# Weight folds in two f16 passes instead of fp32, and another order of the first eleven chunks, in a fused feed-forward, mixing and feed-forward kernel on one core

## The edit

The folds of weight group 3 and the four folds of the down weights take an f16 high half from ScalarE and an f16 low half from VectorE (`bfl_low`, `wdT_lo`), and are done as two f16 matmuls into one bank. The down weights are scaled by `wsc` as they are copied, so this copy waits for the scale. GpSimd makes an f16 copy of the Hadamard matrix and makes the low half of job 1's rows, which VectorE made before. The folds of group 3 come after chunk 4 instead of chunk 3. The loops of ScalarE and VectorE over the first chunks are written out in another order. Semaphores, scratch buffers and the rescaling of constants are left out here.

```diff
@@ -35,6 +35,8 @@
 EPS = 1e-5
 TINY = 1e-30
 NORM_MIN = 1e-18
+ROW_TOP = 2.0 ** 10
+WDT_TOP = 2.0 ** 13
 
 XS = 2.0 ** 10
 WS = 2.0 ** 6
...
@@ -61,6 +63,7 @@
     NB = 3
     HT = TT // 2
     PREP, MIX = 0, 1
+    F16_FOLDS = (3,)
 
 
     MIX_JOB = [3, 4, 5, 6, 7, 8, 9, 10]
...
@@ -459,7 +469,8 @@
                 for kind in (UP, GATE):
                     w_butterfly(pool, q, kind)
 
-
+            pool.wait_ge(had_ready, 1)
+            pool.tensor_scalar(hadh[:, :], had[:, :], 1.0, None, ALU.mult).then_inc(hadh_ready, 1)
             pool.wait_ge(mx_ready, 1)
             pool.wait_ge(wd_scaled[0], 1)
             wd_butterfly(pool, 0, 0, wd_bfl[0])
...
@@ -476,6 +487,8 @@
             pool.wait_ge(mxg_ready, 1)
             pool.tensor_tensor(wdnorm[:, :], mxg[:, 1:2], half[:, :], ALU.pow).then_inc(wdnorm_ready, 1)
 
+            pool.wait_ge(xhl_ready, 3)
+            pool.tensor_tensor(xhl[:, LO], xn[:, PREP], xhl[:, HI], ALU.subtract).then_inc(xhl_ready, 1)
 
             pool.memset(coef[:, :, :, :], 1.0).then_inc(coef_ready, 1)
             pool.wait_ge(dec_in, 16)
...
@@ -586,6 +599,15 @@
             def w_folds(q):
                 if q == 0:
                     pe.wait_ge(had_ready, 1)
+                if q in F16_FOLDS:
+                    pe.wait_ge(hadh_ready, 1)
+                    for kb in range(KB):
+                        pe.wait_ge(bfl_lo, KB * F16_FOLDS.index(q) + kb + 1)
+                        for h in (HI, LO):
+                            mm = pe.matmul(QB[q % 2][kb][:, :], hadh[:, :], bfl_u[:, KB * (q % 2) + kb, h],
+                                           start=(h == HI), stop=(h == LO))
+                        mm.then_inc(w_fold, 1)
+                    return
                 pe.wait_ge(bfl_ready, 2 * q + 2)
                 for kb in range(KB):
                     pe.matmul(QB[q % 2][kb][:, :], had[:, :], bfl[:, q % 2, kb, :], start=True, stop=True)\
...
@@ -638,17 +660,19 @@
                     pe.wait_ge(wlo_ready, 2 * NG)
                 else:
                     pe.wait_ge(wdlo_ready, 2 * (r - 1))
-                pe.matmul(HWD[r][:, :], had[:, :], wdT[:, r % 2, :], start=True, stop=True).then_inc(wd_fold, 1)
+                for h in (HI, LO):
+                    mm = pe.matmul(HWD[r][:, :], hadh[:, :], wdT_u[:, r % 2, h], start=(h == HI), stop=(h == LO))
+                mm.then_inc(wd_fold, 1)
 
             def prepare(K):
 
-                if 1 < K < 4:
-                    w_folds(K)
-                if 1 < K < 3:
-                    w_transposes(K + 1)
+                if K == 2:
+                    w_folds(2)
+                    w_transposes(3)
+                if K == 4:
+                    w_folds(3)
+                    mx_transpose()
                 if K == 5:
-                    mx_transpose()
-                if K == 6:
                     mx_broadcast()
                 if 6 <= K < 10:
                     wd_transposes(K - 6)
...
@@ -871,6 +895,10 @@
                 sc.wait_ge(w_T, q + 1)
                 if q >= 2:
                     sc.wait_ge(w_fold, 2 * (q - 1))
+                if q in F16_FOLDS:
+                    for kb in range(KB):
+                        sc.copy(bfl_u[:, KB * (q % 2) + kb, HI], QB[q % 2][kb][:, :]).then_inc(bfl_hi, 1)
+                    return
                 for kb in range(KB):
                     sc.copy(bfl[:, q % 2, kb, :], QB[q % 2][kb][:, :]).then_inc(bfl_ready, 1)
 
...
@@ -905,9 +933,10 @@
 
             def wdT_copy(r):
                 sc.wait_ge(wd_T, r + 1)
+                sc.wait_ge(wsc_ready, 1)
                 if r >= 2:
                     sc.wait_ge(wd_fold, r - 1)
-                sc.copy(wdT[:, r % 2, :], TWD[r][:, :]).then_inc(wdT_ready, 1)
+                sc.activation(wdT_u[:, r % 2, HI], TWD[r][:, :], ACT.Copy, scale=wsc[:, 0:1]).then_inc(wdT_hi, 1)
 
             def wd_hi(r):
                 sc.wait_ge(wd_fold, r + 1)
...
@@ -925,18 +954,8 @@
 
             def prepare(K):
 
-                if K == 0:
-                    wT_copy(2)
-                if K == 1:
-                    wd_square(1)
-                if K == 2:
-                    w_hi(2)
-                if K == 3:
-                    w_hi(3)
                 if 7 <= K < 10:
                     wd_hi(K - 7)
-                if 6 <= K < 10:
-                    wdT_copy(K - 6)
                 if 7 <= K < 11:
                     wd_hi_down(K - 7)
 
...
@@ -1034,7 +1053,36 @@
             def act_tile(v, n):
                 act_hi(tile_chunk(v, n), KC + 4 * v + n)
 
-            for K in range(KC):
+            def silu(K):
+                c = K % NC
+                sc.wait_ge(gate_done, K + 1)
+                if K >= NB:
+                    sc.wait_ge(a32_ready, K - NB + 1)
+                sc.activation(sil[:, K % NB, :], GB[bank_of(K)][:, :], ACT.Silu,
+                              scale=sug[:, NC + c:NC + c + 1]).then_inc(silu_ready, 1)
+
+            silu(0)
+            w_hi(1)
+            wT_copy(2)
+            silu(1)
+            wd_square(0)
+            scale_rows(3)
+            wd_square(1)
+            act_hi(0, 0)
+            act_hi(1, 1)
+            silu(2)
+            w_hi(2)
+            wT_copy(3)
+            act_hi(2, 2)
+            silu(3)
+            silu(4)
+            w_hi(3)
+            act_hi(3, 3)
+            silu(5)
+            normalise(PREP, 1, 1)
+            act_hi(4, 4)
+            act_hi(5, 5)
+            for K in range(6, KC):
                 j, c = divmod(K, NC)
                 if j in (1, 2) and c >= 6:
                     for t in ((T1, T3) if c == 6 else (T2, T4)):
@@ -1046,22 +1094,11 @@
                         x_unit_hi(u)
                 if c == 4 and j in MIX_OF:
                     normalise(MIX, MIX_OF[j], MIX_OF[j])
-                sc.wait_ge(gate_done, K + 1)
-                if K >= NB:
-                    sc.wait_ge(a32_ready, K - NB + 1)
-                sc.activation(sil[:, K % NB, :], GB[bank_of(K)][:, :], ACT.Silu,
-                              scale=sug[:, NC + c:NC + c + 1]).then_inc(silu_ready, 1)
-                if K == 0:
-                    w_hi(1)
-                if K == 1:
-                    scale_rows(3)
-                    wd_square(0)
-                if K == 4:
-                    normalise(PREP, 1, 1)
+                silu(K)
                 if c == 2 and j == NJC - 1:
                     normalise(MIX, NGRP, 5)
-                if K == 2:
-                    wT_copy(3)
+                if 6 <= K < 10:
+                    wdT_copy(K - 6)
                 if K == LAG - 1:
                     wd_hi(3)
                 act_hi(K, K)
...
@@ -1122,7 +1159,7 @@
                 count[0] += 2 * len(groups)
                 dve.wait_ge(dve_chain, count[0])
                 at = slice(2 * groups[0], 2 * groups[-1] + 2)
-                chained(dve.tensor_scalar(r_max[:, :, at], r_max[:, :, at], TINY, None, ALU.max))
+                chained(dve.tensor_scalar(r_max[:, :, at], r_max[:, :, at], TINY, 1.0 / ROW_TOP, ALU.max, ALU.mult))
                 dve.reciprocal(r_inv[:, :, at], r_max[:, :, at]).then_inc(rinv_ready, len(groups))
 
...
@@ -1132,6 +1169,17 @@
                     dve.scalar_tensor_tensor(wug[:, :, LO, kb, at], QB[q % 2][kb][:, :].rearrange("p (a f) -> p a f", a=2),
                                              sk[:, kb:kb + 1], wug[:, :, HI, kb, at], ALU.mult, ALU.subtract)\
                        .then_inc(wlo_ready, 1)
+
+            def bfl_low(q):
+                for kb in range(KB):
+                    unit = bfl_u[:, KB * (q % 2) + kb]
+                    dve.wait_ge(bfl_hi, KB * F16_FOLDS.index(q) + kb + 1)
+                    dve.tensor_tensor(unit[:, LO], QB[q % 2][kb][:, :], unit[:, HI], ALU.subtract).then_inc(bfl_lo, 1)
+
+            def wdT_lo(r):
+                dve.wait_ge(wdT_hi, r + 1)
+                dve.scalar_tensor_tensor(wdT_u[:, r % 2, LO], TWD[r][:, :], wsc[:, 0:1], wdT_u[:, r % 2, HI],
+                                         ALU.mult, ALU.subtract).then_inc(wdT_ready, 1)
 
             def wd_lo(r):
                 dve.wait_ge(wdhi_ready, 2 * r + 2)
...
@@ -1227,43 +1275,35 @@
                     dve.tensor_tensor(fch[:, :], fch[:, :], cols[:, C_SUD], ALU.mult))
             dve.tensor_reduce(mx[:, 0:1], fch[:, :], AX_X, ALU.max, apply_absolute_value=True).then_inc(mx_ready, 1)
 
-            def feta_scales():
-
+            def mx_over_partitions():
+
+                dve.wait_ge(mx_T, 1)
+                chained(dve.tensor_reduce(m2[:, :], T[0][0:2, 0:P], AX_X, ALU.max))
+                dve.tensor_scalar(m2d[:, :], ident[0:2, 0:2], m2[:, 0:1], None, ALU.mult).then_inc(m2d_ready, 1)
+
+            def mx_copy():
                 dve.wait_ge(mx_bcast, 1)
                 dve.tensor_copy(mxg[:, :], T[0][:, 0:2]).then_inc(mxg_ready, 1)
+
+            def feta_scales():
+
                 dve.wait_ge(wdnorm_ready, 1)
```

(106 more changed lines are left out.)

## The computation

```python
def ffn(x):                        # x: 4096 rows of 256
    x = fwht(x * SU_ug) / 64
    x_up = x @ W_up.T * (Wscale_ug[:1024] * 64)
    x_gate = x @ W_gate.T * (Wscale_ug[1024:] * 64)
    x = silu(x_gate) * x_up
    x = fwht(x * SU_dp) / 64
    return x @ W_down.T * (Wscale_dp * 64)
x = L0_attn_x                      # (16, 256, 256)
x = x + 0.5 * ffn(layernorm(x))
x = x + einsum('bes,st->bet', layernorm(x), Wr + Wc) + bias   # Wr, Wc: triangular, with decay
x = x + 0.5 * ffn(layernorm(x))
```

## The kernel as it stood

| | |
|---|---|
| median of 3 runs | 523.62 us (523.53 to 523.68) |
| profiled execution | 523.54 us, its span 521.8 us |
| TensorE (PE) matmuls busy | 515.5 us, 99% |
| VectorE (DVE) busy | 396.6 us, 76% |
| ScalarE (ACT) busy | 262.6 us, 50% |
| GpSimd (POOL) busy | 182.0 us, 35% |
| granted TensorE clock | 0.999 of full |
| VectorE busy from 30 to 80 us | 38.6 of 50 us |

### Profiler output for the unedited kernel

One profiled execution on the slowest core, in us unless ns is written; L12 is line 12 of the kernel. 1 busy time (PEld: TensorE's weight loads), 2 busy tenths in 40 slices (PEclk: granted clock), 3 DMA queues, 4 the chain that ended last, 5 costly groups with the idle time before them and its releaser, 6 DMA issues.

```text
span 521.8 us, 8352 instructions
## 1 busy us (share of the span) xinstructions
PE 515.5 (99%) x3162; PEld 313.3 (60%) x3162; DVE 396.6 (76%) x696; ACT 262.6 (50%) x462; POOL 182.0 (35%) x191
## 2 busy tenths in 40 slices
PE   7999999999999999999999999999999999999997
PEld 6545555655656656656656656556565555666686
DVE  8987776656978879698897979879766778565552
ACT  4996664436352453624435352452764876454510
POOL 1887497435143241524314143342501570000000
PEclk9999999999999999999999999999999999999999
DMA  8902020201102020110201002030171053000012
GB/s 263 342 2 41 1 41 1 41 2 21 20 1 40 2 41 0 22 21 1 41 1 24 17 2 41 1 80 1 42 141 43 0 103 81 0 28 16 0 41 82
DMA packets 45041, 22.06 MB, mean 42 GB/s; under 512 B 38828, under 2 KB 41672, under 8 KB 45000
## 3 DMA queue, kind: packets, MB, share of 16 engines
q1 hardware_dynamic: 45000, 21.52, 16.1%
HBM read 7.88 MB, written 4.19 MB: 23 GB/s over the span
## 4 chain that ended last, share of the span: by engine, by line
PE 94%; DVE 5%; issue 1%; ACT 1%; POOL 0%; DVEq 0%; ACTq 0%; POOLq 0%
PE Dn L714 27%; PE U L699 16%; PE G L699 16%; PE T L699 14%; PE U L738 5%; PE G L738 4%; PE T L738 3%; PE G L607 1%; PE T L714 1%; PE Dn L731 1%; PE G L714 1%; PE Dn L641 1%; DVE rmax L1119 1%; DVE wug L1132 1%; PE T L731 1%
## 5 line engine op out<-in xcount | busy, mean ns | idle before, releaser
L714 PE MATMUL Dn<-wdn,act 128*128 128x256 f16 x1272 | 156.2, 273 | 0.1
L1002 ACT ACTIVATE act<-a 128x512 f16<-128x512 f32 x116 | 73.1, 630 | 162.7 <-DVE a L1267 151.3
L714 PEld LDWEIGHTS Dn<-wdn,act 128*128 128x128 f16 x1272 | 124.4, 98 | 37.1 <-issue 0.5
L1272 DVE SCALAR_TENSOR_TENSOR act<-act,a 128x512 f16<-128x512 f16 x116 | 100.7, 869 | 0.1
L699 PE MATMUL G<-xT,wug 128*128 128x512 f16 x390 | 95.0, 379 | 0.2 <-DVE wug L1132 0.2
L699 PE MATMUL U<-xT,wug 128*128 128x512 f16 x390 | 94.8, 379 | 0.0
L1267 DVE SCALAR_TENSOR_TENSOR a<-U,beta,sil 128x512 f32<-128x512 f32 x67 | 49.9, 745 | 44.7 <-ACT sil L1052 25.7
L699 PE MATMUL T<-xT,wug 128*128 128x512 f16 x348 | 79.8, 379 | 0.0
L699 PEld LDWEIGHTS U<-xT,wug 128*128 128x128 f16 x390 | 38.2, 98 | 46.0
L699 PEld LDWEIGHTS G<-xT,wug 128*128 128x128 f16 x390 | 38.0, 98 | 35.3 <-issue 1.6
L1052 ACT ACTIVATE sil<-G,sug 128x512 f32<-128x512 f32 x67 | 45.5, 679 | 19.7 <-PE G L699 19.6
(11 more groups left out here) (213 smaller groups left out, 621.8 us busy)
## 6 DMA issues: line engine op xcount, KB each, us to landing
xs<-in_L_attn_x_dram SPq DMA_DIRECT2D x7, 512.0 KB, 10.8
out_dram<-xs SPq DMA_DIRECT2D x14, 256.0 KB, 2.0
wn<-in_L_ffn_W_up_dram SPq DMA_DIRECT2D x4, 256.0 KB, 4.1
wn<-in_L_ffn_W_gate_dram SPq DMA_DIRECT2D x4, 256.0 KB, 4.4
wds<-in_L_ffn_W_down_dram SPq DMA_DIRECT2D x2, 512.0 KB, 6.6
xs<-in_L_attn_x_dram SPq DMA_DIRECT2D x2, 256.0 KB, 3.8
out_dram<-xs SPq DMA_DIRECT2D x4, 128.0 KB, 1.9
xT<-xhl SPq DMA_TRANSPOSE x23, 3.0
```

What stands on the lines that cost most here:

```text
L714: mm = pe.matmul(into[t // 2][:, (t % 2) * D:(t % 2 + 1) * D], acts[SLOT_OF[K]][:, a, t * P:(t + 1) * P], wdn[:, c, w, :], start=(c == 0 a ...
L1002: sc.activation(acts[SLOT_OF[K]][:, HI], a32[:, N % NB, :], ACT.Copy, scale=1.0 / LO_UP)\
L1272: dve.scalar_tensor_tensor(acts[SLOT_OF[K]][:, LO], acts[SLOT_OF[K]][:, HI], -LO_UP, a32[:, N % NB, :], ALU.mult, ALU.add).then_inc(alo_re ...
```

## Measured

Run time went up by 1.2%.

The changed kernel took 530.38 us, median of 4 runs (529.21 to 530.79), against 523.65 us for the kernel before in the same job: ratio 1.0123, 95% interval 1.0111 to 1.0136, so 6.7 us slower. The forecast was 526.6 us, 3.0 us slower, with 527.8 us as the upper end of its range.

The account below looks back on a forecast made before the run. TensorE's matmuls were taken to bound the kernel from 24 us on. Chunk 8 starting 3.3 to 4.9 us later, less 1.3 for three folds and a 0.3 wait, gave likeliest +3.0: 526.6 us, range 524.9 to 527.8.

Parts of the forecast that it names:

- An f16 fold costs half of an fp32 one: Group 3 and down folds on TensorE: 0.43 us each instead of 0.86, six folds saving 2.6 us on the path.
- The rows of job 1 are late and TensorE stands idle: Before chunk 8: it starts at 49.0 to 50.6 us, 3.3 to 4.9 later, with TensorE idle some 5 us.
- Three later folds and a wait give back 1.6 us: After chunk 8 starts: three later down folds give back 1.3 us, and the 0.3 us wait before the last goes.
- TensorE goes on after the wait as it did before: Chunk 8 onward: the sum counts the late start and the savings, with no term for slower matmuls after the wait.
- VectorE has room for six subtractions: On VectorE: six new low-half subtractions of some 0.7 us each, for which it has room.
- Nothing changes behind chunk 11: Later part of the kernel, behind the down folds: the prediction's sum has no term for any change there.
- The rival that the f16 folds themselves, or their low halves, are the loss: Rival in the follow-ups: above 528 us with rows earlier, near 523.6 us in new order with fp32 folds; no chance given.

Follow-up runs that it names:

- with 4.5 us idle: The changed kernel with the low half of job 1's rows made on VectorE instead of GpSimd: 528.72 us, ratio 1.0102 to the kernel before.
- the kernel with 3.4 us: The changed kernel in its new order, with all folds in fp32 and no low-half subtractions for them on VectorE: 530.12 us, ratio 1.0119 to the kernel before.

## Afterwards

### Why the prediction was wrong

The main cause of the measured outcome is that the rows of job 1 came late, and that TensorE paid for the wait twice. The changed kernel took 530.38 us against 523.65, where 526.6 was forecast; with job 1's rows made ready earlier, by reordering ScalarE and VectorE and making the rows' low half on VectorE again, and with the f16 folds left in place, it took 525.03 us. Of the 6.7 us lost, 5.35 came back with this one wait.

- **An f16 fold costs half of an fp32 one: right.** A fold of 128x512 went from 0.86 us to 0.43 us in the chain, the price of two chunk matmuls. The Trainium skill, in "FP8 and Floating Point Precision", section "TensorE Precision Notes", says that a true fp32 matmul makes four passes through the array; the trace agrees, since 0.86 us is four times the 0.215 us of one f16 matmul of this width. The four down folds alone, in the old order, made the kernel faster: 522.76 us against 523.86.
- **The rows of job 1 are late and TensorE stands idle: right, its size at the upper edge.** The prediction put the start of chunk 8 at 49.0 to 50.6 us, from the order of VectorE's steps, GpSimd's slower subtraction and the 3.0 us landing. It was 50.57 us, 4.9 us later than before, with 5.4 us of idle TensorE. With the low half alone put back on VectorE it was 49.69 us, so the engine of the subtraction was 0.9 us of that and the place in VectorE's order the rest. Terms of the working were off both ways, so the size is in part luck: chunk 6 ended at 41.3 us and not near 40.4, the subtraction on GpSimd took 2.5 us and not 2.2 to 2.4, and the last instruction of the feta scales, taken at 1.07 us, took 0.29.
- **Three later folds and a wait give back 1.6 us: right.** From the start of chunk 8 to that of chunk 11 it was 11.51 us before and 12.98 after; the 3.0 us of slower work below, less 1.6, make that difference.
- **TensorE goes on after the wait as it did before: wrong, 3.0 us.** The sum, a start 3.3 to 4.9 us later less what the folds and a shorter wait give back, counted the wait as idle time only. TensorE stood idle for 5.4 us, and from 50 to 56 us the granted clock was 0.50, half of full: the twelve matmuls of chunk 8 took 5.3 us, not 2.6, the transposes behind them 0.76 us, not 0.44, and the clock was 1.00 again from 57 us on. This is the step that failed. With 24 matmuls without use put into the wait, the same twelve took 2.8 us at 1.00 and the kernel 527.8 us, 2.6 us less than the changed one. The Trainium skill, in "TensorE: Matmul & The Clock Gate", section "What's actually happening", describes a gate that sets the array's clock by how busy it has recently been; the run with filled idle time agrees with that.
- **VectorE has room for six subtractions: wrong, though it cost little here.** VectorE was busy 9.90 of 10 us from 30 to 40 us, against 9.03 in the kernel before and 8.16 in the new order with fp32 folds. The low halves of the weight groups were awaited 0.9 us in all, 0.2 before; but the new order with fp32 folds has the same 0.9, so this wait comes with the order and not with the subtractions. With job 1's rows made ready earlier, TensorE waited 1.1 us for low halves of the transposed down weights, which are among the six subtractions, and 0.8 us for a low half of the folded down weights, neither of which the changed kernel shows behind its wait for job 1; that version was still 1.4 us slower than the kernel before. How much of the 0.8 us is the subtractions' and how much the order's was not separated.
- **Nothing changes behind chunk 11: wrong, 0.9 us.** The sum had no such term. TensorE waits 1.0 us near 415 us for a sum by VectorE, in every profile of the new order taken near the full clock, but in neither of the old order; before, there was a wait of 0.5 us for ScalarE instead, and all waits behind chunk 11 are 1.5 us against 0.5. The low half of the activations that VectorE makes just ahead of that sum took 1.74 us, and began 0.08 us after a GpSimd instruction had. In the kernel before it took 0.68 us, and the same GpSimd instruction began behind it (the changed kernel first):

```profile
412.52 1.27 POOL L549 TENSOR_TENSOR wn<-xn 128x512 f32<-128x512 f32 x1
412.60 1.74 DVE L1312 SCALAR_TENSOR_TENSOR wb<-wb,a 128x512 f16<-128x512 f16 x1
```

```profile
405.87 0.68 DVE L1272 SCALAR_TENSOR_TENSOR wb<-wb,a 128x512 f16<-128x512 f16 x1
...
406.57 1.26 POOL L536 TENSOR_TENSOR wn<-xn 128x512 f32<-128x512 f32 x1
```

- **What stays open:** why the two engines meet there in the new order only. No run kept them apart, so that the GpSimd instruction is what made this step slow is not shown.

With 4.9 late, 3.0 for the slower work behind the wait, 1.6 given back and 0.9 afterwards the profiled difference of 7.25 us is accounted for. The rival that the f16 folds themselves, or their low halves, are the loss does not hold: the new order with fp32 folds took 530.12 us, and the four f16 down folds alone, in the old order, gain 1.1 us. The f16 folds of weight group 3 were not run alone.

### What to carry to other kernels

Before an order of steps is changed, list for each engine what the next tile's inputs wait for, to the last landing, and compare the landing with the moment when the busiest engine needs it: here chunk 8 had started within 0.6 us of the landing, and the low half of its rows began 4.55 us later after the change. When a wait on TensorE is a few microseconds long, price it with the slow matmuls behind it as well (here 3.0 us on top of 5.4), and look at the granted clock of the next window. Savings on the full engine that are bought with work on another engine that is itself nearly full can come back as waits: here 1.1 us for the low halves of the down weights, once the wait for job 1 was gone.

### What the runs showed of the hardware that was not expected

- TensorE's clock followed its idle time, in kernels that otherwise differ little. In the profiled executions TensorE stood idle 5.4 us and all of chunk 8 went slowly (5.3 us); with 4.5 us idle it took 4.45 us; with 3.4 us idle it took 2.8 us, at a mean clock of 0.999; with the idle time filled it took 2.8 us. The other three executions of the kernel with 3.4 us were granted 0.996 to 0.997 and took 1.1 to 1.4 us longer than the profiled one.
- The same kernel does not always meet the slow clock for equally long. Three of the four executions of the changed kernel had a mean granted clock of 0.994 and took 530.0 to 530.8 us; the fourth had 0.997 and took 529.21 us. With the low half back on VectorE it was the other way round: three at 0.997 took 528.6 to 528.8 us, one at 0.994 took 529.83. The kernel before, whose clock stayed at 0.999 to 1.00, ranged over 0.3 us beside the changed kernel and over 0.7 us beside the experiments. Not all of the scatter is the clock: the profiled executions lie up to 0.7 us apart at 11 us already, where the kernels do the same.
- The subtraction of 128x1024 from f32 and f16 to f16 took 2.5 us on GpSimd. On VectorE the same instruction took between 1.22 and 2.17 us in the kernel before, 2.17 in the median of twelve, and 1.62 for the rows of job 1.
